# Layer 1 of a graph network kernel in pairs of chunks, with GpSimd's gathers of a pair begun once the last gather of the pair behind has landed

### What does this kernel compute?

```python
xl = x @ W
a_src = xl @ att_src
a_dst = xl @ att_dst
e = jax.nn.leaky_relu(a_src[src] + a_dst[dst], NEG_SLOPE)
m = jax.ops.segment_max(e, dst, num_segments=N)
e = jnp.exp(e - m[dst])
denom = jax.ops.segment_sum(e, dst, num_segments=N)
alpha = e / (denom[dst] + SM_EPS)
out = jax.ops.segment_sum(alpha[:, None] * xl[src], dst, num_segments=N) + bias_gat
h = _bn_relu(out @ W1 + b1, g1, be1)
h = _bn_relu(h @ W2 + b2, g2, be2)
return h + x
```

### Which lines change?

Every step of layer 1 works on two chunks at a time. The leaky ReLU, the maximum over slots, the turned maximum's column, the exponential of the logits and the sum over slots are one instruction for both chunks; masking, the running maximum, the shift, the rescaling and the addition stay one for each chunk. VectorE's and ScalarE's lead, 4 and 5 chunks, is now 4 and 5 pairs. The window loads of adw have 4 slots instead of 8 and are issued once the logits of a pair two behind have been formed. GpSimd issues the eight gathers of a pair together; ahead of them it waits until chunk p * 2 + 15, the second one of the pair just behind, has landed in full, and until pair p, whose slots it fills anew, has been summed up.

```diff
-            def body(c, u, peeled):
-                if u % U == 0 and not (peeled and c + U >= NC):
-                    load_bases(sp, m, bases, c + U)
-                sp.wait_ge(largest, c + 1)
-                if not (peeled and c + U >= NC):
-                    load_window(u % U)
+            def body(p, v, peeled):
+                c, u = p * 2, 2 * v
+                if u % U == 0 and not (peeled and c + 4 >= NC):
+                    load_bases(sp, m, bases[0:min(U, NC - 4 - c)] if peeled else bases, c + 4)
+                sp.wait_ge(summed_logit, p + 1)
+                if not (peeled and c + 4 >= NC):
+                    for i in range(2):
+                        load_window(u + i, u % U + i)
                 if u % B == 0 and not (peeled and c + 2 * B >= NC):
                     sp.wait_ge(xl_in[u + B - 1], landed(c, u, 16 * K, V) + past[u + B - 1])
                     load_src((c - u) * K + (u // B + 2) * (B * K), u // B)
-            over_chunks(sp, body, NC, V)
+            over_chunks(sp, body, NC // 2, V // 2)
...
-            def body(c, u, peeled):
-                pool.wait_ge(summed, c + 1 + LEAD)
-                gather(c + V, u, peeled and c + V == NC - 1)
-            over_chunks(pool, body, NC - V, V)
+            def body(p, v, peeled):
+                pool.wait_ge(xl_in[(2 * v - 1) % V], landed(p * 2 + V - 1, (2 * v - 1) % V, 16 * K, V) + past[(2 * v - 1) % V])
+                pool.wait_ge(summed, p + 1)
+                for i in range(2):
+                    gather(p * 2 + V + i, 2 * v + i, peeled and p * 2 + V + i == NC - 1)
+            over_chunks(pool, body, (NC - V) // 2, V // 2)
...
+            def sum_up(p, v):
+                pe.wait_ge(slots_summed, p + 1)
+                for i in range(2):
+                    for k in range(K):
+                        nc.tensor.matmul(ps_sum[:, i, 0:W], xg[:, 2 * v + i, k, 0:D], pw[:, i, k], start=(k == 0), stop=(k == K - 1))
+                    mm = nc.tensor.matmul(ps_sum[:, i, W:2 * W], ones, pws[:, i], start=True, stop=True)
+                mm.then_inc(summed, 1)
+
+            def body(b, v, peeled):
+                there = lambda ahead: not (isinstance(b, int) and not 0 <= b + ahead < NC // 2)
+                if there(2):
+                    spread_max(b + 2, (v + 2) % (V // 2))
+                if there(4):
+                    turn_top(b + 4, (v + 4) % (V // 2))
+                if there(1):
+                    sum_up(b + 1, (v + 1) % (V // 2))
+            for b in range(-4, 0):
+                body(b, b, True)
+            over_chunks(pe, body, NC // 2, V // 2)
...
+            def weigh(p, v, j):
+                for i in range(2):
+                    base = known_base(nc, act, bases[j + i])
+                    act.wait_ge(shifted, p * 2 + i + 1)
+                    nc.scalar.copy(third[:, bass.ds(base, W)], newm[:, i]).then_inc(max_written, 1)
+                    nc.scalar.activation(fade[:, v % 2, i], fade[:, v % 2, i], ACT.Exp)
+                if not (isinstance(p, int) and p == 0):
+                    act.wait_ge(summed, p)
+                nc.scalar.activation(pw.rearrange("p i k w -> p (i k w)"), ps_lg[:, v % 4], ACT.Exp).then_inc(weighed, 1)
+
+            def logits(p, v):
+                if not (isinstance(p, int) and p < 2):
+                    act.wait_ge(leaky, p - 1)
+                for i in range(2):
+                    c, u = p * 2 + i, 2 * v + i
+                    act.wait_ge(ad_in[u % 4], landed(c, u % 4, 16, 4))
+                    short = 16 * (K - -(-LAST // P)) if isinstance(c, int) and c == NC - 1 else 0
+                    act.wait_ge(xl_in[u], landed(c, u, 16 * K, V) + past[u] - short)
+                    for k in range(K):
+                        last = nc.scalar.activation(raw[:, 2 * (v % 2) + i, k], adw[:, u % 4], ACT.Identity, bias=xg[:, u, k, D:D + 1])
+            def body(b, v, peeled):
+                there = lambda ahead: not (isinstance(b, int) and not 0 <= b + ahead < NC // 2)
+                if v == 0:
+                    load_bases(act, m, bases[0:V] if peeled else bases, b * 2)
+                if there(5):
+                    logits(b + 5, (v + 5) % (V // 2))
+                if there(1):
+                    weigh(b + 1, (v + 1) % (V // 2), 2 * v + 2)
+            for b in range(-5, 0):
+                body(b, b, True)
+            over_chunks(act, body, NC // 2, V // 2)
...
+            def max_column(p, v):
+                dve.wait_ge(turned, p + 1)
+                if not (isinstance(p, int) and p == 0):
+                    dve.wait_ge(spread, p)
+                nc.vector.tensor_reduce(col[:, v % 2], ps_turned[:, v % 2], AX, ALU.max).then_inc(column, 1)
...
+            def body(b, v, peeled):
+
+
+                there = lambda ahead: not (isinstance(b, int) and not 0 <= b + ahead < NC // 2)
+                ahead = lambda n: (v + n) % (V // 2)
+                if v == 0:
+                    load_bases(dve, m, bases[0:V] if peeled else bases, b * 2)
+                if there(2):
+                    max_column(b + 2, ahead(2))
+                if there(4):
+                    leak(b + 4, ahead(4))
+                    find_off(b + 4, 0)
+                    mask(b + 4, ahead(4), 0)
+                    find_off(b + 4, 1)
+                if there(1):
+                    running = new_max(b + 1, ahead(1), 0, 2 * v + 2)
+                if there(4):
+                    mask(b + 4, ahead(4), 1)
+                if there(1):
+                    shift(b + 1, ahead(1), 0, running)
+                if there(0):
+                    window = rescale(b, v, 0, 2 * v)
+                    add_up(b, 0, window)
+                if there(1):
+                    running = new_max(b + 1, ahead(1), 1, 2 * v + 2)
+                if there(4):
+                    find_top(b + 4, ahead(4))
+                if there(1):
+                    shift(b + 1, ahead(1), 1, running)
+                if there(0):
+                    window = rescale(b, v, 1, 2 * v)
+                    add_up(b, 1, window)
+                if there(1):
+                    sum_slots(b + 1, ahead(1))
...
-            def body(c, u, peeled):
-
-
-                done = lambda ahead: peeled and c + ahead >= NC
-                if u == 0:
-                    load_bases(dve, m, bases[0:U] if peeled else bases, c)
-                if not done(3):
-                    max_column(c + 3, (u + 3) % U)
-                if not done(4):
-                    find_off(c + 4, (u + 4) % U)
-                if not done(2):
-                    running = new_max(c + 2, (u + 2) % U, u + 2)
-                if not done(4):
-                    mask(c + 4, (u + 4) % U)
-                if not done(2):
-                    shift(c + 2, (u + 2) % U, running)
-                window = rescale(c, u, u)
-                if not done(4):
-                    find_top(c + 4, (u + 4) % U)
-                add_up(c, u, window)
-                if not done(1):
-                    sum_slots(c + 1, (u + 1) % U)
-                dve.wait_ge(added, c + 1)
-            over_chunks(dve, body, NC, U)
+            for b in range(-4, 0):
+                body(b, b, True)
+            over_chunks(dve, body, NC // 2, V // 2)

```

More of the change, by code:

```diff
@@ L993, in edges1 @@
         src_in = [sem(f"src1_in{i}") for i in range(2)]
-        ad_in = [sem(f"ad_in{u}") for u in range(U)]
+        ad_in = [sem(f"ad_in{u}") for u in range(4)]
         xl_in = m["rows_in"]
@@ L997, in edges1 @@
         summed_logit, leaky, off_ready, masked = sem("summed_logit"), sem("leaky"), sem("off_ready"), sem("masked")
-        largest, turned, column = sem("largest"), sem("max_turned_and_spread"), sem("max_column")
-        max_step, shifted = sem("max_step"), sem("shifted")
+        largest, turned, column = sem("largest"), sem("max_turned"), sem("max_column")
+        spread, max_step, shifted = sem("max_spread"), sem("max_step"), sem("shifted")
         weighed, summed, rescaled, added, set_up = sem("weighed1"), sem("summed1"), sem("rescaled"), sem("added1"), sem("set_up")
@@ L1007, in edges1 @@
         idx = sb("idx1", [P, 2, B * K], I32)
-        adw = sb("adw", [P, U, W])
+        adw = sb("adw", [P, 4, W])
         xg = sb("xg", [P, V, K, ROW1])
@@ L1011, in edges1 @@
         raw, off, pw = m["raw"], m["off"], m["pw"]
-        top = sb("top", [P, 2, W])
-        col = sb("col", [W, 2])
+        top = sb("top", [P, 2, 2, W])
+        col = sb("col", [W, 2, 2])
         newm = sb("newm", [P, 2, W])
-        drop = sb("drop", [P, 2, W])
+        fade = sb("fade", [P, 2, 2, W])
         pws = sb("pws", [P, 2, W])
         ps_lg = ps("ps_lg", [P, 4, G])
-        lg, fade = ps_lg[:, :, 0:K * W].rearrange("p b (k w) -> p b k w", w=W), ps_lg[:, :, K * W:(K + 1) * W]
+        lg = ps_lg.rearrange("p b (i k w) -> p b i k w", i=2, w=W)
         ps_tops = ps("ps_tops", [P, 2, G])
-        ps_top, ps_max = ps_tops[:, :, 0:P], ps_tops[:, :, P:P + W]
```

(128 more changed lines are left out.)

### What did one profiled run look like?

The page is one execution under the profiler, slowest core; times in us unless marked ns, Lnnn a source line. Parts: engine busy times, 40 slices in busy tenths (PEclk is TensorE's granted clock), DMA queues, the critical chain, the costliest instruction groups (busy, mean ns, idle before and its releaser), DMA issues. The chain is left out here.

```text
span 4741.1 us, 77636 instructions
## 1 busy us (share of the span) xinstructions
PE 3853.6 (81%) x19682; PEld 3226.5 (68%) x19683; DVE 3154.3 (67%) x8278; ACT 1093.5 (23%) x4035; POOL 3393.8 (72%) x3437
## 2 busy tenths in 40 slices
PE   6888889989898889988988977777777777777778
PEld 5777777877777777777877755555555556555555
DVE  1877777766767777777546766666666666666657
ACT  3101000000100100000134433333333333333324
POOL 3677777777777777777357777777777777777752
PEclk9888777777867887787687555555555555555559
DMA  7666666666666666666323222222222222222224
GB/s 282 181 183 187 181 177 185 175 178 176 190 174 179 184 184 180 183 180 179 109 85 97 60 60 60 60 60 61 60 60 60 60 60 58 60 60 60 60 60 150
DMA packets 374943, 592.70 MB, mean 125 GB/s; under 512 B 150977, under 2 KB 203431, under 8 KB 373399
## 3 DMA queue, kind: packets, MB, share of 16 engines
q0 software_dynamic: 132880, 330.18, 26.1%
q1 hardware_dynamic: 241000, 254.83, 18.0%
q10 hardware_dynamic: 1008, 7.02, 0.4%
HBM read 551.16 MB, written 40.54 MB: 125 GB/s over the span
## 5 line engine op out<-in xcount | busy, mean ns | idle before, releaser
L393 POOL DMA_INDIRECT kv_g<-kv_table,idx x1661 | 1681.4, 1012 | 566.0 <-issue 497.6
L1075 POOL DMA_INDIRECT xg<-xl_table,idx x1661 | 1603.9, 966 | 519.1 <-issue 497.7
L1140 PEld LDWEIGHTS ps_sum<-pw,xg 128*128 128x128 f32 x3328 | 741.1, 328 | 164.9 <-DVE pws L1281 164.9
L1140 PE MATMUL ps_sum<-pw,xg 128*128 128x64 f32 x3328 | 819.3, 428 | 3.8 <-DVE pws L1281 2.2
L452 PE MATMUL ps_sum<-kv_g,hot 128*64 128x136 f32 x3328 | 611.6, 341 | 240.7 <-issue 240.2
L1127 PE MATMUL ps_tops<-ident,top 128*64 128x128 f32 x832 | 286.1, 448 | 540.4 <-DVE top L1253 540.0
L452 PEld LDWEIGHTS ps_sum<-kv_g,hot 128*64 128x64 f32 x3328 | 485.1, 168 | 309.2 <-issue 304.1
L438 PE MATMUL ps_pair<-w,eat 128*128 128x128 f32 x3328 | 619.9, 343 | 5.4 <-issue 5.4
L438 PEld LDWEIGHTS ps_pair<-w,eat 128*128 128x128 f32 x3328 | 527.6, 242 | 110.5 <-issue 70.1
L442 PE MATMUL ps_pair<-qw,hott 64*128 64x128 f32 x3328 | 586.5, 327 | 2.8 <-DMA qw<-q_table 2.8
L1239 DVE SCALAR_TENSOR_TENSOR ps_lg<-raw 128x256 f32<-128x256 f32 x416 | 184.2, 443 | 596.5 <-ACT raw L1188 590.0
(11 more groups left out here) (162 smaller groups left out, 4774.6 us busy)
## 6 DMA issues: line engine op xcount, KB each, us to landing
eat<-in_edges SPq DMA_DIRECT2D x416, 256.0 KB
local<-local_table SPq DMA_DIRECT2D x416, 128.0 KB, 3.7
kv_g<-kv_table,idx POOLq DMA_INDIRECT x1661
xg<-xl_table,idx POOLq DMA_INDIRECT x1661, 2.5
qw<-q_table SPq DMA_DIRECT2D x416, 32.0 KB
adw<-ad_row SPq DMA_DIRECT2D x416, 32.0 KB, 4.7
kv_table<-kv_out SPq DMA_DIRECT2D x25, 512.0 KB, 2.6
xl_table<-xl SPq DMA_DIRECT2D x25, 264.0 KB, 2.7
```

What stands on the lines that cost most here:

```text
L393: nc.gpsimd.indirect_dma_start(out=kv[:, u, k, 0:2 * D], out_offset=None, in_=m["kv_table"], in_offset=bass.IndirectOffsetOnAxis(ap=idx[:, ...
L1075: nc.gpsimd.indirect_dma_start(out=xg[:, u, k], out_offset=None, in_=m["xl_table"], in_offset=bass.IndirectOffsetOnAxis(ap=idx[:, u // B, ...
L1140: nc.tensor.matmul(ps_sum[:, b, 0:W], xg[:, u, k, 0:D], pw[:, b, k], start=(k == 0), stop=(k == K - 1))
```

### How fast was the old version?

| what | us |
|---|---|
| median of 3 runs | 4732.18 (4726.6 to 4739.07) |
| the profiled execution's own time | 4742.87 |
| its span | 4741.1 |
| GpSimd busy in the span | 3393.8 (72%) |
| TensorE busy in the span | 3853.6 (81%) |
| VectorE busy in the span | 3154.3 (67%) |
| layer 1's gathers, first to last start | 2469.1 to 4585.4 |

### Faster or slower?

Run time went up by 10.1%.

The changed kernel took 5214.23 us (5203.39 to 5224.69) against 4733.26 us, each the median of 8 runs: 1.1007 times the time of before, 95% interval 1.0989 to 1.1025. That is 481 us slower, where 300 + 20 had been forecast. The profiled execution has a span of 5207.5 us against 4741.1, 466 us more.

What follows compares the result with a forecast made beforehand. The prediction took GpSimd's gathers, issued without a break, to bound the kernel. It summed 4732 + 300 (landing waits) + 20 (deeper stagger) = 5052 us and predicted 5050 us, range 4995 to 5120 us.

Steps and rivals of the forecast that it cites:

- 300 + 20: Layer 1: some 300 us for 200 landing waits plus 20 us for the deeper stagger, on top of 4732 us.
- The change adds a landing wait to the path, so the kernel gets slower: GpSimd's gathers in layer 1: the new wait lies on the path, 260 to 350 us; slower with 0.95.
- 1.3 to 1.7 us a pair: GpSimd's eight gathers of a pair: 11.6 to 11.9 us with the landing wait instead of 10.2 us.
- Fewer and larger instructions on VectorE remove work that isn't on the path: VectorE, about 6.5 us of a pair's 10.2, and ScalarE: merging instructions saves nothing on the path; no size given.
- Some 10 us at the start and 10 us at the end for the deeper stagger: Wait for the first sum and stretch behind the last gather: four pairs' stagger adds about 10 us each.
- The strongest way to the other side: Waits cost nothing, cheaper vector work shortens long gathers, some 20 ns for each of 1661: 4700 us; faster 0.03.

### Why was the prediction wrong: the direction held, the wait was under-sized, and the pairs were taken to be free?

**The main cause.** Layer 1 is bound by GpSimd, which issued its 1661 gathers one behind the other, one in 1.27 us. The new wait stops it at each pair until its last gather has landed and it has started again. 199 times the gap before a gather is 2.45 us instead of 0.30 us: 428 of the 466 us between the two traces. Two runs show it: the wait put alone into the kernel in single chunks cost 436 us (4734 to 5170 us), and taken out of the changed kernel it gave back 350 us (5214 to 4864 us). Of the 161 us by which the loss exceeded the forecast, this term is 128 (428 where 300 stood); by the traces the start, the end, longer issue gaps and the gathers' own time make 19 more.

**"The change adds a landing wait to the path, so the kernel gets slower": right.** 1.1007 times the time (1.0989 to 1.1025), with 300 + 20 us forecast and 481 measured.

**"1.3 to 1.7 us a pair": the term that was mis-sized; it is 2.15 us.** The forecast read when a landing is over from ScalarE's start, 2.6 to 2.8 us after the gather's, and put at most 0.3 us on top for GpSimd. ScalarE's part held (2.62 us in the trace after). GpSimd, on the same semaphore and value, starts its next gather 0.77 us later, at 3.39 us. (The forecast's bounds were also rounded loosely: 11.6 to 11.9 us for a pair less 10.2 us is 1.4 to 1.7 us, and 200 x 1.7 is 340 us, not 350. That changes nothing.) The wake-up could have been read from the trace before, at the one place where GpSimd waits long for another engine. Its timeline there:

```profile
2554.85 0.63 PE L1141 MATMUL ps_sum<-pws,w 128*128 128x64 f32 x2
...
2556.37 0.94 POOL L1075 DMA_INDIRECT xg<-xl_table,idx  x1 [7.37 <-PE ps_sum L1141]
```

TensorE's sum ends at 2555.48 us and GpSimd's gather starts 0.89 us later. VectorE, after a sum of TensorE in the changed kernel, starts 0.11 us later (5072.85 + 0.63 = 5073.48 us, then 5073.59):

```profile
5072.85 0.63 PE L1148 MATMUL ps_sum<-pws,w 128*128 128x64 f32 x2
5073.59 0.29 DVE L1301 TENSOR_TENSOR acc<-acc,ps_sum 128x128 f32 x1 [4.50 <-PE ps_sum L1148]
```

The page of the kernel before has the landing itself, 2.5 us after the issue as the median:

```profile
xg<-xl_table,idx POOLq DMA_INDIRECT x1661, 2.5
```

2.5 + 0.89 is 3.4 us from gather to gather, as measured. With 3.39 - 1.25 = 2.14 us a pair the same sum gives 4733 + 428 + 20 = 5181 us, out of the forecast's range as the measured time is. The cost is only paid by a wait that isn't met yet: with the wait on a chunk that had landed long before, the kernel took 4865 us, as without a wait (4864 us).

**"Fewer and larger instructions on VectorE remove work that isn't on the path": wrong in its conclusion.** Without the wait the pairs alone take 4864 us, 130 more than the kernel before. VectorE is not the bound, but its larger leaky ReLU lengthens GpSimd's gathers. Both of its inputs lie in SBUF, and in the pairs a gather that began up to 0.3 us before it, or up to 0.5 us after its start, ended only 0.82 us after its end. As one instruction of 0.68 us for a pair it held gathers up to 0.83 us, where 0.44 us for a chunk held them up to 0.26 us. All 1661 gathers of layer 1 in the kernel before, and in the pairs without the wait:

```profile
L1075 POOL DMA_INDIRECT xg<-xl_table,idx x1661 | 1603.9, 966 | 519.1 <-issue 497.7
```

```profile
L1078 POOL DMA_INDIRECT xg<-xl_table,idx x1661 | 1691.4, 1018 | 527.0 <-issue 500.8
```

The gathers' own time is 88 of the 123 us between these two traces; the rest is 25 us behind the last gather, 6 us more until the first sum and 4 us ahead of the first gather. With its second input taken from PSUM (which is no longer the leaky ReLU) the same kernel took 4735 us, and with it cut in halves 4766 us.

**Why this hid in the changed kernel.** There the gathers take 962 ns on the mean, hardly more than when undisturbed. The wait on the landing starts GpSimd and, through ScalarE, the leaky ReLU at fixed distances from each other, and few gathers begin where they are held: 22 of 649 from 3000 to 4000 us, against 86 of 753 without the wait. So the two costs don't add: 130 + 436 = 566 us apart, 481 us together, 85 less. The pairs alone change the gathers' own time by +88 us, the wait alone by -15 (1603.9 to 1588.9 us), both together by -7, so some 80 of the 85 us lie there. That the fixed distance does it is read from the traces and was not varied by itself. So the forecast's second error cost it little in the changed kernel, and that is luck: nothing in its working said so.

**"Some 10 us at the start and 10 us at the end for the deeper stagger": the sum was about right, the split wasn't.** The start cost 5 us more, the end 23: from the last gather's start to the store of the denominators 5076.6 - 5029.0 = 47.6 us, before 4609.5 - 4585.4 = 24.1 us. At the end VectorE isn't busy for 6.5 us a pair, it waits for TensorE between.

**"The strongest way to the other side, landings already over when the eighth gather is issued": not so.** 199 of the 200 waits stood still until a landing, 2.45 us on the mean.

### What carries over to other kernels?

Where an engine that sets the pace is to wait, take the price from a place where that same engine wakes, and count from the start of its last instruction to the start of its next: another engine on the same semaphore may be the best part of a microsecond earlier. A larger instruction on an engine with time to spare may not be free for its neighbour; here the one with both inputs in SBUF wasn't, and the others were. Before merging, look whether the pacing engine's instruction has more than one length in the trace, and what the other engine was doing when it was long. Here a landing wait one chunk further back cost nothing (4865 against 4864 us), so if such an order is wanted at all it should be asked of something that has already landed.

### What did the runs show of the hardware?

- GpSimd starts its next gather 0.77 us after ScalarE starts on the same semaphore and value, and 0.88 us or so after the end of a TensorE sum that it waited for; VectorE needs 0.11 us after such a sum.
- An indirect DMA on GpSimd, 0.94 us when undisturbed, takes up to 1.77 us when VectorE runs a 128x512 scalar_tensor_tensor with both inputs in SBUF, and then ends 0.81 to 0.82 us after that instruction, wherever from 0.3 us before its start to 0.5 us after it the DMA began. With one of the two inputs in PSUM the longest gather was 1.07 us.
- Gathers were held that began up to 0.3 us before VectorE's instruction of 0.68 us, but in the kernel before, with 0.44 us, only those that began after its start. The instruction's length alone doesn't set that front edge: with the pair's leaky ReLU in two instructions of 0.42 us, 27 of 34 gathers that began 0.3 to 0.1 us before the first were held too, by 0.07 to 0.25 us. What sets it stays open: in both of these kernels another reduction runs directly ahead of the leaky ReLU, which may matter, and it wasn't tried.
